# Two steps of a softplus move from ScalarE and VectorE to GpSimd in a selective-scan decoder layer

## The chip, the cores and the metric

The kernel runs on one NeuronCore of one Trainium2 chip. The metric is the device time of one execution in microseconds. Inputs are float32.

## The reference, cut to what matters

A pre-norm decoder layer on a batch of 8 sequences of 112 rows of 512 values: a selective-scan (Mamba) block, a cross-attention block and a quantised feed-forward block, each with a residual. The change lies in the first block, in `delta`.

```python
proj = hidden_states @ W_in + b_in
hidden, gate = jnp.split(proj, 2, axis=-1)
conv_out = jax.nn.silu(_causal_depthwise_conv(hidden, conv_w, conv_b))
dt_in, Bm, Cm = jnp.split(conv_out @ W_x, [DT_RANK, DT_RANK + N_], axis=-1)
delta = jax.nn.softplus(dt_in @ W_dt + b_dt)
# scan over t, for each channel d and state n, with A = -exp(a_log)
#   h = exp(delta * A) * h + (delta * conv_out) * B;   y = sum_n h * C
y = y + conv_out * d_param
y = y * jax.nn.silu(gate)
return y @ W_out + b_out
```

## The kernel before

The channels (1024) lie in 8 tiles of 128 partitions, the 112 time steps along the row, so a wide tensor of one sequence is 128 x 896. One sequence's scan is cut into 16 **units**, each of 2 channel tiles by 4 states (also 128 x 896). The sequences ("batches") are pipelined: while batch b is scanned, the projections, the convolution and the softplus of batch b+1 are made. Each engine runs its own hand-ordered list: `period` walks 16 **slots** per batch, the table `LAGS` says in which slot a unit gets its step on each engine (decay factors on ScalarE two slots after the unit's number, inputs on VectorE three, the scan on VectorE four, the multiplication with C on GpSimd four, the sum over states on TensorE six, the gate on VectorE nine), and `SLOTS` says in which slot the steps for batch b+1 come. Period 0 and the last two are written out; six run in a loop of two.

For each unit, ScalarE writes the factors `dA` in 8 activations (L1146). VectorE multiplies the inputs into `u` (L1440) and runs the scan (L1457). GpSimd multiplies the states `h` with C (L1015) and for 9 of 16 units also adds two halves (L1019). TensorE sums the states into `yb` (L1283). VectorE applies the gate (L1476). Once per group of four units VectorE makes `dtx = dt * conv` (L1427), which shows as `u<-dt,conv`. `u` and `dtx` lie in PSUM; everything else named here lies in SBUF, but for the matmul banks. `dA` is a ring of 4 units: ScalarE may write unit k's factors when the scan of unit k-4 is done.

The softplus of the next batch is made in seven wide steps. With z the argument, ScalarE makes e = exp(-|z|) (L1114 and L1116, in place of `hid`), then **one** = 1 + e into `dt` (L1120), and later ln(one) (L1125, in the place of e). VectorE makes **sum** = max(z, 0) + e (L1404, slot 14), **lost** = (one - 1) - sum (L1411, slot 15; it gives back what rounding 1 + e lost), and in slot 1 of the next period **softplus**: dt = ln(one) - lost (L1418). The semaphores are `exp_done`, `one_done`, `sum_done`, `lost_ready`, `ln_done` and `dt_ready`. GpSimd's list has waits that serve no data of its own (`after_shared`): ahead of the multiplication of unit 9 it waits for `sum_done`, ahead of unit 10 for `lost_ready` and the `dtx` of the third group after it, ahead of unit 12 for `dt_ready`, and ahead of one unit of four for a `dtx`.

Of the kernel before, what the change touches and what calls it, by code (L numbers as in the profile page):

```python
# [16 lines left out]
ALU = mybir.AluOpType  # L17
ACT = mybir.ActivationFunctionType
AX_X = mybir.AxisListType.X

P = 128
# [9 lines left out]

    z=12, parts=14, lost=15, res=15, last_res=11, sp=1,

# [725 lines left out]
def decoder_block(nc, x, ctx_kv, W_in, b_in, conv_w, conv_b, W_x, W_dt, b_dt, W_out, b_out, a_log, d_param,  # L759
                  wq, wk, wv, wo, w1, w2, out):  # L760
    B, L, DM = x.shape
# [4 lines left out]
    KD, CT = DM // P, DI // P  # L766
# [13 lines left out]
    with ExitStack() as top:  # L780
        def sem(name):
            return top.enter_context(nc.semaphore(name))
# [20 lines left out]
        with ExitStack() as ctx:  # L803
            def sb(name, shape, dt=F32):
                return ctx.enter_context(nc.sbuf_tensor(name, shape, dt))
# [22 lines left out]
            dt = [sb(f"dt{p}", [P, CT, L]) for p in range(2)]  # L828
            bc = [sb(f"bc{p}", [P, 2, N, L]) for p in range(2)]
            dtin = sb("dtin", [P, L])  # L830
            bcT = sb("bcT", [2 * N, L])
# [18 lines left out]
            vec_psum, vec_ready, a_exp, a_ready = sem("vec_psum"), sem("vec_ready"), sem("a_exp"), sem("a_ready")  # L850
            cleared = sem("cleared")
            conv_first, raw_gates = sem("conv_first"), sem("raw_gates")
            sums_open = sem("sums_open")
# [66 lines left out]
            with nc.Block() as block:  # L920
# [66 lines left out]
                def _(pool):  # L987
# [11 lines left out]
                    def after_shared(b, k):  # L999

                        if isinstance(b, int) and b == B - 1:
                            return
                        for slot, done in (("parts", sum_done), ("lost", lost_ready), ("sp", dt_ready)):
                            if k == (at[slot] - C_LAG - 1) % UNITS:
                                pool.wait_ge(done, b + 2)
                        if (k + C_LAG + 1 - INPUT_LAG) % UPC == 0:
                            ahead = k + C_LAG + 1 - INPUT_LAG
                            pool.wait_ge(dtx_ready, GROUPS * b + ahead // UPC + 1)

                    def outputs(b, p, k):  # L1010
# [10 lines left out]
                        i.then_inc(hc_ready, 1)  # L1021

                    def period(b, p, late, this, more):
                        for s in range(UNITS):
                            unit = unit_at(b, p, s, C_LAG, late, this)
                            if unit and not taken(unit[0], unit[2]):
                                outputs(*unit)
# [10 lines left out]
                def _(act):  # L1038
# [73 lines left out]
                    def exp_of(b, p):  # L1112
                        act.wait_ge(z_ready, 2 * b + 2)
                        nc.scalar.activation(e, z[:, :, :], ACT.Abs).then_inc(abs_done, 1)  # L1114
                        act.wait_ge(abs_done, b + 1)
                        nc.scalar.activation(e, e, ACT.Exp, scale=-1.0).then_inc(exp_done, 1)  # L1116
                        act.wait_ge(exp_done, b + 1)
                        due(act, dtx_ready, GROUPS * (b - 1))
                        due(act, dA_ready, UNITS * (b - 1))
                        nc.scalar.activation(dt[p][:, :, :], e, ACT.Identity, bias=1.0).then_inc(one_done, 1)  # L1120

# [74 lines left out]
                    keep_xp(0, yb[0][:, 0:L], yb[1][0:2 * N, 0:L])  # L1196
                    exp_of(0, 0)
                    ln_of(0, 0)
                    run(act, period)
# [178 lines left out]
                def _(dve):  # L1378
# [107 lines left out]
                    def period(b, p, late, this, more):  # L1486
                        for s in range(UNITS):
                            if this and s == at["sp"]:
                                softplus(b, p)
                            if more and s == at["parts"]:  # L1490
                                softplus_sum(b + 1)
                            if more and s == at["lost"]:
                                softplus_lost(b + 1, 1 - p)
                            unit = unit_at(b, p, s, INPUT_LAG, late, this)
# [85 lines left out]
```

## Time and profile before

| | |
|---|---|
| three runs | 827.96, 830.17, 830.50 us; median 830.17 |
| profiled execution | 826.82 us, span of its instructions 825.0 us |
| scan block | from the start to about 515 us of the span |
| the two later blocks | from there to the end; GpSimd has no work in them |
| period from one softplus to the next | 55.3 us, seven softplus windows in periods 0 to 6 |

An engine's row in a list in order of time reads: start, duration, engine, line, operation, output and inputs with shapes, count, and in brackets the idle time before it with the instruction that ended it. Successive instructions of one engine overlap at their edges, so the distance of their starts is a little less than the duration (0.98 us instead of 1.07 for a wide VectorE step).

### The profile page before, as it was taken

Reading aid. Unit: us, or ns where it says so; the run is one execution under the profiler, and the core shown is the slowest. Engines: PE = TensorE matmul, PEld = TensorE weight load, DVE = VectorE, ACT = ScalarE, POOL = GpSimd, SP = SyncE. Lnnn points to the kernel's source line nnn. Section 1 sums busy time; section 2 is a strip of 40 time slices with the busy share of each in tenths; the row PEclk is TensorE's granted clock in tenths of the full one; section 3 lists DMA queues with packets and bytes.
Section 4 is the critical chain, followed back from the end, with each engine's and each line's share of the span. In section 5 each row is a group of like instructions: output and inputs, shape, how many; then the busy total and the mean of one; then the engine's idle time right before and its main releaser. Section 6 shows DMA issues by size and latency. Waiting matters only on the chain. (4 is left out here: it accounts for less than half of the span.)

```text
span 825.0 us, 13874 instructions
## 1 busy us (share of the span) xinstructions
PE 721.6 (87%) x4812; PEld 611.1 (74%) x4812; DVE 619.4 (75%) x694; ACT 595.9 (72%) x1592; POOL 351.6 (43%) x210
## 2 busy tenths in 40 slices
PE   3888699898998998999986597997999999986995
PEld 3888599698796996987965355885889888754553
DVE  4558699999999999999999996314344454376983
ACT  1549999999999999999999871455333332258782
POOL 0416578688688696886886972000000000000000
PEclk9999899999999999999998689898999999998998
DMA  9730200201102002011026100991111001000101
GB/s 233 277 128 1 90 2 2 103 10 52 62 0 90 23 0 102 11 39 74 0 90 231 45 22 7 301 267 56 49 49 35 18 34 38 1 1 2 33 23 33
DMA packets 18499, 54.31 MB, mean 66 GB/s; under 512 B 2449, under 2 KB 3473, under 8 KB 16914
## 3 DMA queue, kind: packets, MB, share of 16 engines
q1 hardware_dynamic: 18450, 53.72, 19.6%
q8 instruction: 23, 0.38, 0.2%
q14 instruction: 26, 0.21, 0.1%
HBM read 48.32 MB, written 5.39 MB: 65 GB/s over the span
## 5 line engine op out<-in xcount | busy, mean ns | idle before, releaser
L1015 POOL TENSOR_TENSOR h<-h,bc 128x896 f32<-128x896 f32 x126 | 263.4, 2091 | 129.9 <-DVE h L1457 71.6
L1146 ACT ACTIVATE dA<-dt,a_neg 128x111 f32<-128x111 f32 x1024 | 292.5, 376 | 9.0 <-DVE h L1457 7.9
L1457 DVE TENSOR_TENSOR_SCAN h<-dA,u 128x896 f32<-128x896 f32 x128 | 257.2, 2010 | 11.7 <-ACT dA L1146 11.7
L1283 PE MATMUL yb<-h,ident 128*128 128x224 f32 x736 | 167.1, 375 | 28.9 <-POOL h L1019 13.4
L1283 PEld LDWEIGHTS yb<-h,ident 128*128 128x128 f32 x736 | 142.2, 202 | 46.9 <-issue 15.6
L1440 DVE TENSOR_TENSOR u<-u,bc 128x896 f32<-128x896 f32 x128 | 140.5, 1098 | 4.9 <-DVE u L1427 1.3
L1217 PE MATMUL pre<-hT,w_in 128*128 (+1 forms) x960 | 112.2, 277 | 3.3 <-DMA w_in<-in_L_attn_W_in_dram 3.0
L1217 PEld LDWEIGHTS pre<-hT,w_in 128*128 128x128 f32 x960 | 111.9, 194 | 3.7 <-issue 3.1
L1019 POOL TENSOR_TENSOR h<-h 128x448 f32<-128x448 f32 x70 | 79.3, 1133 | 5.5
L1294 PE MATMUL pre<-w_out,ym 128*112 128x512 f32 x128 | 58.3, 597 | 8.1 <-ACT z L1108 7.2
L1234 PE MATMUL pre<-hid,diag 128*128 128x112 f32 x512 | 59.8, 276 | 3.0 <-ACT hid L1057 3.0
L1234 PEld LDWEIGHTS pre<-hid,diag 128*128 128x128 f32 x512 | 58.8, 192 | 4.7 <-ACT hid L1057 4.7
L1294 PEld LDWEIGHTS pre<-w_out,ym 128*112 128x112 f32 x128 | 22.0, 177 | 34.8 <-issue 28.4
L675 PE MATMUL ob<-zT,wvT 128*128 128x112 f32 x256 | 33.8, 275 | 0.0
L739 PE MATMUL probb<-w2T,hqT 128*112 128x512 bf16 x128 | 30.7, 396 | 2.8 <-ACT hqT L434 2.8
L611 PE MATMUL kb<-hxT,hT 128*128 128x112 f32 x256 | 32.2, 286 | 0.7 <-DVE hxT L490 0.7
L611 PEld LDWEIGHTS kb<-hxT,hT 128*128 128x128 f32 x256 | 30.8, 200 | 1.2 <-DVE hxT L490 0.9
L675 PEld LDWEIGHTS ob<-zT,wvT 128*128 128x128 f32 x256 | 31.2, 192 | 0.0
L703 PE MATMUL probb<-woT,oT 128*112 128x512 f32 x64 | 30.6, 624 | 0.2 <-DVE oT L513 0.2
L283 PE MATMUL kb<-w1T,xqT 128*112 128x512 bf16 x128 | 30.3, 391 | 0.2 <-ACT xqT L261 0.2
L611 PE MATMUL kb<-qT,w_in 128*128 128x112 f32 x256 | 30.1, 276 | 0.0
L611 PEld LDWEIGHTS kb<-qT,w_in 128*128 128x128 f32 x256 | 29.2, 192 | 0.0
(186 smaller groups left out, 964.2 us busy)
## 6 DMA issues: line engine op xcount, KB each, us to landing
bc<-bc_dram SPq DMA_DIRECT2D x8, 1792.0 KB, 6.6
raw<-in_L_ffn_w_dram SPq DMA_DIRECT2D x2, 4096.0 KB, 29.5
w_in<-in_L_attn_W_in_dram SPq DMA_DIRECT2D x8, 512.0 KB, 6.8
hT<-in_ctx_dram SPq DMA_DIRECT2D x4, 750.0 KB
kv<-in_ctx_dram SPq DMA_DIRECT2D x4, 750.0 KB
w_out<-in_L_attn_W_out_dram SPq DMA_DIRECT2D x1, 2048.0 KB, 13.7
x_dram<-x SPq DMA_DIRECT2D x8, 224.0 KB, 2.3
xa<-x_dram SPq DMA_DIRECT2D x8, 224.0 KB, 7.9
```

The source lines that it names most:

```text
L611: i = nc.tensor.matmul(dst[:, m * L:(m + 1) * L], w[:, k, m * P:(m + 1) * P], src[:, k, :], start=(k == 0), stop=(k == KD - 1))
L675: i = nc.tensor.matmul(ob[:, m * L:(m + 1) * L], wvT[:, k, m * P:(m + 1) * P], zT[:, k, :], start=False, stop=(k == KD - 1))
L739: i = nc.tensor.matmul(outb[0:L, :], hqT[:, k, :], w2T[:, k, :], start=(k == 0), stop=(k == HT - 1))
L1015: i = nc.gpsimd.tensor_tensor(states, states, of_states(bc[p], 1, k), ALU.mult)
L1019: i = nc.gpsimd.tensor_tensor(states[:, :, 0:NU // 2, :], states[:, :, 0:NU // 2, :], states[:, :, NU // 2:NU, :], ALU.add)
L1146: i = nc.scalar.activation(dA[:, k % RA, (c * NU + n) * L + 1:(c * NU + n + 1) * L], dt[p][:, ct, 1:L], ACT.Exp, scale=a_neg[:, ct, state: ...
L1217: i = nc.tensor.matmul(dst[:, c * L:(c + 1) * L], w_in[:, k, (first + c) * P:(first + c + 1) * P], turned(b, k), start=(k == 0), stop=(k = ...
L1234: i = nc.tensor.matmul((pre1, pre0)[half][:, c * L:(c + 1) * L], diag[:, k, 4 * half + c, :], hid[:, 4 * half + c, k:k + L], start=(k == 0 ...
L1283: i = nc.tensor.matmul(yb[g % 2][:, 0:NC * L].rearrange("p (c t) -> p c t", c=NC), ident[:, :], h[:, k % RH, :, n, :], start=False, skip_g ...
L1294: i = nc.tensor.matmul(pre0[0:L, :], y[p][:, c, :], w_out[:, c, :], start=(c == 0), stop=(c == CT - 1))
L1440: nc.vector.tensor_tensor(u[:, k % RU, 0:NC * NU * L].rearrange("p (c n t) -> p c n t", c=NC, n=NU), dtx.unsqueeze(2).broadcast_to([P, NC, ...
L1457: nc.vector.tensor_tensor_scan(states, dA[:, k % RA, :], u[:, k % RU, 0:NC * NU * L], 0.0, ALU.mult, ALU.add).then_inc(scan_done, 1)
```

## The change

ScalarE no longer makes one (but for the first batch, where the code stays in the prologue), and VectorE no longer makes lost in the loop. GpSimd gets three instructions per batch: `one_of` (dt = e + 1), `err_of` (a new tile, err = dt - 1) in slot 13 ahead of unit 9, and `lost_of` (z = err - z) in slot 14 ahead of unit 10. GpSimd's wait for `lost_ready` ahead of unit 10 goes.

```diff
-    z=12, parts=14, lost=15, res=15, last_res=11, sp=1,
+    z=12, parts=14, one=13, lost=14, res=15, last_res=11, sp=1,
...
+            err = sb("err", [P, CT, L])
...
-                        for slot, done in (("parts", sum_done), ("lost", lost_ready), ("sp", dt_ready)):
+                        for slot, done in (("parts", sum_done), ("sp", dt_ready)):
...
+                    def one_of(b, p):
+
+                        pool.wait_ge(exp_done, b + 1)
+                        due(pool, dtx_ready, GROUPS * (b - 1))
+                        due(pool, dA_ready, UNITS * (b - 1))
+                        pool.sem_inc(one_seen, 1)
+                        nc.gpsimd.tensor_scalar(dt[p][:, :, :], e, 1.0, None, ALU.add).then_inc(one_done, 1)
+
+                    def err_of(b, p):
+
+                        pool.wait_ge(one_done, b + 1)
+                        due(pool, lost_ready, b)
+                        pool.sem_inc(one_seen, 1)
+                        nc.gpsimd.tensor_scalar(err[:, :, :], dt[p][:, :, :], 1.0, None, ALU.subtract).then_inc(err_done, 1)
+
+                    def lost_of(b):
+
+                        pool.wait_ge(sum_done, b + 1)
+                        pool.wait_ge(err_done, b)
+                        nc.gpsimd.tensor_tensor(z[:, :, :], err[:, :, :], z[:, :, :], ALU.subtract).then_inc(lost_ready, 1)
+
                     def period(b, p, late, this, more):
                         for s in range(UNITS):
+                            if more and s == at["one"]:
+                                one_of(b + 1, 1 - p)
+                                err_of(b + 1, 1 - p)
+                            if more and s == at["lost"]:
+                                lost_of(b + 1)
                             unit = unit_at(b, p, s, C_LAG, late, this)
...
                         nc.scalar.activation(e, e, ACT.Exp, scale=-1.0).then_inc(exp_done, 1)
-                        act.wait_ge(exp_done, b + 1)
-                        due(act, dtx_ready, GROUPS * (b - 1))
-                        due(act, dA_ready, UNITS * (b - 1))
-                        nc.scalar.activation(dt[p][:, :, :], e, ACT.Identity, bias=1.0).then_inc(one_done, 1)
...
-                            if more and s == at["lost"]:
-                                softplus_lost(b + 1, 1 - p)
```

GpSimd's list in the loop, before, from unit 9 (first multiplication) to unit 12 (last); `h<-h,bc` is a multiplication with C, `h<-h` the addition of halves:

```order
L1005 REGISTER_ALU [waits scan_done]
L1015 TENSOR_TENSOR h<-h,bc 128x896 [waits sum_done]
L1013 REGISTER_ALU
L1008 REGISTER_ALU [waits lost_ready,scan_done]
L1015 TENSOR_TENSOR h<-h,bc 128x896 [waits dtx_ready]
L1013 REGISTER_ALU
L1015 TENSOR_TENSOR h<-h,bc 128x896 [waits scan_done]
L1018 REGISTER_ALU
L1019 TENSOR_TENSOR h<-h 128x2x224 [waits prod_done]
L1013 REGISTER_ALU
L1015 TENSOR_TENSOR h<-h,bc 128x896 [waits dt_ready,scan_done]
```

The same stretch after, from one to the addition of unit 11:

```order
L1032 TENSOR_SCALAR dt<-hid 128x896 [waits dA_ready,exp_done,dtx_ready]
L1039 TENSOR_SCALAR err<-dt 128x896 [waits one_done,lost_ready]
L1016 REGISTER_ALU
L1018 TENSOR_TENSOR h<-h,bc 128x896 [waits sum_done,scan_done]
L1045 TENSOR_TENSOR z<-err,z 128x896 [waits err_done,sum_done]
L1016 REGISTER_ALU
L1011 REGISTER_ALU [waits scan_done]
L1018 TENSOR_TENSOR h<-h,bc 128x896 [waits dtx_ready]
L1016 REGISTER_ALU
L1018 TENSOR_TENSOR h<-h,bc 128x896 [waits scan_done]
L1021 REGISTER_ALU
L1022 TENSOR_TENSOR h<-h 128x2x224 [waits prod_done]
```

Three instructions come in ahead of unit 10, and the wait for `lost_ready` ahead of it is gone, while unit 10 keeps its wait for `dtx_ready`.

VectorE's list in the loop, before, from sum (`z<-z,hid`) through the inputs of unit 11 and the scan of unit 10 (`h<-dA,u`) to lost (`z<-dt,z`) and the next `dtx`:

```order
L1404 SCALAR_TENSOR_TENSOR z<-z,hid 128x896 [waits exp_done]
L1440 TENSOR_TENSOR u<-u,bc 128x896 [waits scan_done]
L1453 REGISTER_ALU
L1457 SCALAR_TENSOR_TENSOR h<-dA,u 128x896 [waits nsum_done,u_done,dA_ready]
L1411 SCALAR_TENSOR_TENSOR z<-dt,z 128x896 [waits sum_done,one_done]
L879 REGISTER_ALU
L1427 TENSOR_TENSOR u<-dt,conv 128x2x112 [waits u_done]
```

The same stretch after:

```order
L1431 SCALAR_TENSOR_TENSOR z<-z,hid 128x896 [waits exp_done]
L1467 TENSOR_TENSOR u<-u,bc 128x896 [waits scan_done]
L1480 REGISTER_ALU
L1484 SCALAR_TENSOR_TENSOR h<-dA,u 128x896 [waits nsum_done,u_done,dA_ready]
L882 REGISTER_ALU
L1454 TENSOR_TENSOR u<-dt,conv 128x2x112 [waits u_done]
```

The step lost has left the list, so `dtx` follows the scan of unit 10 directly.

## Rows read from the trace of the kernel before

**Rows 1.** The page's busy times (us, share of the span, instructions) by engine:

```profile
PE 721.6 (87%) x4812; PEld 611.1 (74%) x4812; DVE 619.4 (75%) x694; ACT 595.9 (72%) x1592; POOL 351.6 (43%) x210
```

**Rows 2.** Stretches from exp to exp: length, busy us by engine, clock, DMA share, GB/s:

```profile
153.95:209.28 55.33, 52.21 (x350) 46.53 (x349) 54.43 (x44) 54.93 (x173) 43.42 (x25) 1.00 0.12 43
209.28:264.63 55.35, 52.06 (x349) 46.42 (x348) 54.42 (x44) 54.95 (x174) 43.41 (x25) 1.00 0.12 42
```

**Rows 3.** VectorE in order of time around one softplus: start, duration, instruction, idle before:

```profile
207.07 2.01 DVE L1457 TENSOR_TENSOR_SCAN h<-dA,u 128x896 f32<-128x896 f32 x1
209.32 1.09 DVE L1404 SCALAR_TENSOR_TENSOR z<-z,hid 128x896 f32<-128x896 f32 x1 [0.24 <-ACT hid L1116]
...
213.26 1.06 DVE L1411 SCALAR_TENSOR_TENSOR z<-dt,z 128x896 f32<-128x896 f32 x1
214.24 0.39 DVE L1427 TENSOR_TENSOR u<-dt,conv 128x224 f32<-128x224 f32 x1
214.66 1.10 DVE L1440 TENSOR_TENSOR u<-u,bc 128x896 f32<-128x896 f32 x1
...
219.62 2.01 DVE L1457 TENSOR_TENSOR_SCAN h<-dA,u 128x896 f32<-128x896 f32 x1
221.55 1.07 DVE L1418 TENSOR_TENSOR dt<-hid,z 128x896 f32<-128x896 f32 x1
```

**Rows 4.** ScalarE in order of time, the same stretch:

```profile
208.33 0.95 ACT L1116 ACTIVATE hid<-hid 128x896 f32<-128x896 f32 x1
209.32 0.96 ACT L1120 ACTIVATE dt<-hid 128x896 f32<-128x896 f32 x1
210.18 2.32 ACT L1146 ACTIVATE dA<-dt,a_neg 128x111 f32<-128x111 f32 x8
```

**Rows 5.** GpSimd in order of time, one addition of halves:

```profile
227.79 1.13 POOL L1019 TENSOR_TENSOR h<-h 128x448 f32<-128x448 f32 x1
```

**Rows 6.** VectorE in order of time, the dtx during that addition and what follows:

```profile
228.51 0.67 DVE L1427 TENSOR_TENSOR u<-dt,conv 128x224 f32<-128x224 f32 x1
229.39 1.10 DVE L1440 TENSOR_TENSOR u<-u,bc 128x896 f32<-128x896 f32 x1 [0.21 <-DVE u L1427]
```

**Rows 7.** GpSimd in order of time, its last multiplication in the scan block:

```profile
503.76 2.07 POOL L1015 TENSOR_TENSOR h<-h,bc 128x896 f32<-128x896 f32 x1 [5.68 <-DVE h L1457]
```

**Rows 8.** VectorE in order of time, a product of two SBUF tensors near that end:

```profile
505.63 1.15 DVE L1464 TENSOR_TENSOR h<-h,bc 128x896 f32<-128x896 f32 x1
```

**Rows 9.** GpSimd in order of time around the softplus at 209 us, units 8 to 12:

```profile
206.20 2.09 POOL L1015 TENSOR_TENSOR h<-h,bc 128x896 f32<-128x896 f32 x1
210.49 2.10 POOL L1015 TENSOR_TENSOR h<-h,bc 128x896 f32<-128x896 f32 x1 [2.20 <-DVE z L1404]
214.71 2.10 POOL L1015 TENSOR_TENSOR h<-h,bc 128x896 f32<-128x896 f32 x1 [2.12 <-DVE u L1427]
218.36 2.08 POOL L1015 TENSOR_TENSOR h<-h,bc 128x896 f32<-128x896 f32 x1 [1.55 <-DVE h L1457]
220.52 1.13 POOL L1019 TENSOR_TENSOR h<-h 128x448 f32<-128x448 f32 x1
```

**Rows 10.** Groups by line, GpSimd's operations with at most one input (mean ns last):

```profile
L990 POOL TENSOR_SCALAR_AFFINE_SELECT ident<-ident 128x128 f32<-128x128 f32 x1 | 0.3, 293 | 0.2 <-POOL ident L988 0.2
L988 POOL MEMSET ident<- 128x128 f32 x1 | 0.2, 204 | 0.3 <-POOLq L1570 0.3
```

**Rows 11.** ScalarE from 242.9 us, the factors of unit 6 after one earlier activation:

```profile
242.78 2.61 ACT L1146 ACTIVATE dA<-dt,a_neg 128x111 f32<-128x111 f32 x9
```

**Rows 12.** VectorE in order of time, two scans (units 2 and 9) of the next period:

```profile
239.85 2.01 DVE L1457 TENSOR_TENSOR_SCAN h<-dA,u 128x896 f32<-128x896 f32 x1
...
262.39 2.01 DVE L1457 TENSOR_TENSOR_SCAN h<-dA,u 128x896 f32<-128x896 f32 x1
```

**Rows 13.** ScalarE in order of time, the exp at the end of that period:

```profile
263.68 0.95 ACT L1116 ACTIVATE hid<-hid 128x896 f32<-128x896 f32 x1
```

**Rows 14.** VectorE in order of time, the sum of the second softplus window:

```profile
153.98 1.09 DVE L1404 SCALAR_TENSOR_TENSOR z<-z,hid 128x896 f32<-128x896 f32 x1 [1.15 <-ACT hid L1116]
```

More of the change, by code:

```diff
@@ L851, in decoder_block @@
             cleared = sem("cleared")
+            err_done = sem("err_done")
+            one_seen = sem("one_seen")
             conv_first, raw_gates = sem("conv_first"), sem("raw_gates")
@@ L1197, in _ @@
                     exp_of(0, 0)
+                    act.wait_ge(exp_done, 1)
+                    nc.scalar.activation(dt[0][:, :, :], e, ACT.Identity, bias=1.0).then_inc(one_done, 1)
                     ln_of(0, 0)
```

## The prediction

> **What bounds the kernel now.** I read the page's busy table first: GpSimd is busy 351.6 us of 825, VectorE 619.4, ScalarE 595.9 [rows 1], so over the span GpSimd has room. The table by stretches says more. From exp to exp of two successive batches it is 55.3 us; in it ScalarE is busy 54.9 us, VectorE 54.4 and GpSimd 43.4 [rows 2]. In the scan block two engines are full at once, and a microsecond taken from one alone buys nothing: both have to give. The change takes one wide step from each, seven times.
>
> The list in order of time shows which of the two leads. The scan of unit 9 ends at 207.07 + 2.01 = 209.08 us, and VectorE sits idle 0.24 us until sum starts at 209.32, released by exp [rows 3], which ended at 208.33 + 0.95 = 209.28 [rows 4]. ScalarE leads by a quarter of a microsecond per period; VectorE has that much slack. Call 209.08 here, and its like in every period, A: the moment at which VectorE is ready for sum. All times below count from A. Softplus, the step that closes the window, ends at 221.55 + 1.07 = 222.62 [rows 3], which is A + 13.54.
>
> **A third resource.** The two rows that decide this case are a `dtx` (product of two SBUF tensors) that starts at 228.51 while GpSimd adds halves from 227.79 to 228.92. It lasts 0.67 us instead of 0.39 [rows 3] and ends 0.26 us after GpSimd's addition, and the next step of VectorE starts 0.47 us after it [rows 5, 6]. The same is seen for a wide step: a product that starts at 505.63, while GpSimd multiplies until 505.83, ends at 506.78, 0.95 us after GpSimd [rows 7, 8]. So a VectorE step with two SBUF inputs does not read while a GpSimd step reads; it starts when that one has ended. I call what they share the port. The scan and `u` don't show it, their second input being in PSUM. This agrees with the Trainium skill, "SBUF — State Buffer", section "Who interferes with whom": a VectorE instruction with two SBUF inputs and a GpSimd instruction that reads SBUF exclude each other, and the one that starts second waits for the whole of the other. By that rule the three new GpSimd steps speak against this change, whose steps sum, `dtx` and softplus all have two SBUF inputs.
>
> **The change part by part.** ScalarE: one goes. Exp starts at 208.33 and the next factors at 210.18 [rows 4]; without one they follow exp 0.86 us after its start, as they now follow one. That is 0.99 us per period off ScalarE's path: 55.34 - 0.99 = 54.35. The first batch keeps its one in the prologue: nothing there.
>
> VectorE: lost goes from the place between 213.26 and 214.24 [rows 3], 0.98 us. With no wait at all VectorE would need 55.34 - 0.24 - 0.98 = 54.1 us, a quarter less than ScalarE. If nothing came in return, ScalarE would set the end and seven windows would give 7 x 0.99 = 6.9 us.
>
> GpSimd: one, err and lost come in. Lost is a subtraction of two 128x896 tensors, the shape of the multiplication: 2.09 us [rows 9], 2.17 with the handover of 0.08 that follows (sum ends at 210.41, the multiplication starts at 210.49 [rows 3, 9]). One and err have a single input, and the trace has no such step at this size. Bounds: the multiplication of 896 columns takes 2.09 us and the addition of 448 takes 1.13 [rows 9], so a column costs 2.14 ns and an instruction 0.17 us besides. The 128-column select with one input takes 0.293 us, the fill without input 0.204 [rows 10]; less 0.17 that is 0.96 and 0.27 ns per column, or 1.03 and 0.41 us for 896. The upper end is the two-input step, 2.09. I take T = 1.0, from the select, which reads one tensor as these do. As an estimate from the Trainium skill, "GPSIMD Engine Reference", section "Elementwise — side-by-side cycle accounting", a port-bound body takes 1.03 cycles per element at 1.2 GHz, or 0.77 us for 896; a tight loop's best case of 1.8 cycles makes 1.34; no row here shows either at this size. With the 0.17 above these would put T at 0.94 or 1.5, and the sum below at -0.1 or +1.0 us per window.
>
> Now the window, with everything that needs the port in a row. First its start. VectorE can't be arbitrarily late against ScalarE: the factors of unit 6 start at 242.78 + 0.28 = 243.06 [rows 11] and need the scan of unit 2, which ends at 239.85 + 2.01 = 241.86 [rows 12]; ScalarE has 1.20 us to spare. From these two points it is 21.57 us to the end of exp (264.63 [rows 13]) and 22.54 to the end of the scan of unit 9 (264.40 [rows 12]). So once VectorE is the later one and ScalarE waits for it there, exp ends at A - 0.96. GpSimd ends unit 8 at 206.20 + 2.09 = 208.29, A - 0.79 [rows 9], so one starts at about A - 0.74, ahead of sum. Then, each behind the other on the port: one 1.00, sum 1.00 (0.95 and a little), err 1.08, unit 9 2.17, `dtx` 0.30, lost 2.17, unit 10 2.17, unit 11 2.17, its addition 1.13, softplus 1.06. Together 14.25 us, ending at A + 13.51. Before it was A + 13.54.
>
> That is the forecast: the port takes over. VectorE's freed 0.98 us is spent waiting at sum (0.3), at `dtx` (0.3) and above all at softplus (0.7), and ScalarE's 0.99 becomes a wait for the scan. Two points in the row I had to choose. `Dtx` reaches the port at about A + 4.25 (sum's start 0.31, then 213.26 - 209.32 = 3.94 [rows 3]), unit 9 leaves it at 4.43: `dtx` gets in ahead of lost by 0.2 us. Softplus would be ready at 4.81 + 6.92 = A + 11.73 (from the end of `dtx` at 214.63 to the end of the scan at about 221.55 [rows 3]), unit 11's multiplication ends at 11.32: softplus comes behind the addition, by 0.4 us. Seven windows at -0.03 make -0.2 us. The first one has no such lag and costs more, but VectorE's wait of 1.15 us at the second sum [rows 14] takes most of that up. Nothing else becomes late: ln needs one some 8 us after exp, and the last factors of a window have over a microsecond behind softplus. The profiled execution took 826.8 us against a median of 830.2 in the runs; -0.2 on either is 826.6 and 830.0.
>
> **Rivals.**
>
> *Faster.* Either T is at 0.8, just long enough that `dtx` still comes in first: two steps 0.2 shorter, 0.4 x 7 = 2.8 us, 827.2. Or GpSimd's handovers are 0.15 us longer each than I count, unit 11's multiplication ends when softplus is already waiting, and softplus takes the port ahead of the addition: it then ends at about A + 12.9, 0.65 x 7 = 4.5 us, 825.6. The full 6.9 us (823.3) needs a port that is free, against [rows 6, 8]. Chance 0.27.
>
> *Slower, by the order at lost.* Between unit 9 and lost nothing is waited for, so GpSimd may go on without letting VectorE in; and with T under 0.8, or if single-input steps don't hold the port, unit 9 ends ahead of `dtx`. Lost then goes first. `Dtx` ends at 6.98 instead of 4.81, the scan of unit 11 3.65 us later (as from 214.63 to 218.28, when unit 11 starts on GpSimd [rows 3, 9]) at 10.6, unit 11 and its addition until 14.0, softplus until 15.06: 1.5 us per window, 7 x 1.5 = 10.5, 840.5. With a port that single-input steps leave free it is 0.5 per window, 833.7. The change takes away exactly the wait that kept GpSimd off the port until `dtx`. Chance 0.2.
>
> *Slower, by T.* The forecast turns at T = 1.0. Each 0.1 us more costs 0.2 per window; it shows from T = 1.2 (+2.8 us), and at 1.5 it is 7.0 us, 837.0. Against it stands the select's row. Chance 0.13.
>
> **How the numbers follow.** Forecast of no change 0.40, faster 0.27, slower 0.20 + 0.13. A measurement of this kernel can tell about 0.3%, 2.5 us, from no change. The likeliest case holds 827.5 to 832.5. Cases of both signs hold most of the chance, so the range goes on to the better part of each: 825 (softplus ahead of the addition) to 838 (T of 1.5, or lost first in most windows). Below lies only the free port, above only lost first in every window or a T beyond 1.5.
>
> **What would show it.** One and err as GpSimd steps with their durations, for T; sum, `dtx` (the one at unit 12) and softplus on VectorE with durations above 1.09, 0.39 and 1.07 us, for the waits at the port; the order of `dtx` and lost; idle time on ScalarE ahead of the factors of units 3 and 6, released by a scan. From sum to sum 55.3 us would be the forecast, 54.4 the free port, 56 and more one of the slower cases. The forecast is wrong if those VectorE steps keep their old durations.

## The result, and the profile after

The changed kernel takes 833.8 us in the median of nine runs (833.05 to 838.01), the kernel before 827.67 (825.51 to 830.5). The ratio is 1.0085, with a 95% interval of 1.0071 to 1.0100: slower, where no change was forecast. (The forecast counted from 830.17, the median of the first three runs of the kernel before, which are among these nine.) The profiled execution took 833.71 us, its span is 831.9.

The busy table of the changed kernel, to set beside [rows 1]:

```profile
PE 723.6 (87%) x4812; PEld 611.0 (73%) x4812; DVE 625.6 (75%) x687; ACT 590.3 (71%) x1585; POOL 410.3 (49%) x231
```

GpSimd has 58.7 us more. ScalarE has 5.6 us less, most of the 6.9 (7 x 0.99) that the forecast took off its path. VectorE lost seven wide steps and yet is busy 6.2 us longer: its steps wait while they count as busy. The windows from one sum to the next (columns: start:end, length, busy time and instructions of each engine, granted TensorE clock, DMA share, GB/s), beside [rows 2]:

```profile
97.38:155.43 58.05, 50.53 (x335) 46.83 (x336) 55.25 (x42) 54.26 (x174) 51.77 (x28) 0.92 0.09 33
155.43:211.83 56.40, 52.20 (x350) 46.53 (x349) 55.25 (x43) 54.11 (x173) 51.77 (x28) 1.00 0.09 35
211.83:268.30 56.47, 52.14 (x349) 46.48 (x348) 55.30 (x44) 54.18 (x174) 51.77 (x28) 1.00 0.13 48
```

A period was 55.3 us and is 56.4. GpSimd's busy time rose from 43.4 to 51.8 us, by 8.4 where 4.2 were forecast (T + T + 2.17). Its list in the third window, in order of time, shows where (compare [rows 9]):

```profile
212.05 3.22 POOL L1032 TENSOR_SCALAR dt<-hid 128x896 f32<-128x896 f32 x1 [1.45 <-ACT hid L1145]
215.49 2.46 POOL L1039 TENSOR_SCALAR err<-dt 128x896 f32<-128x896 f32 x1 [0.21 <-POOL dt L1032]
217.91 2.08 POOL L1018 TENSOR_TENSOR h<-h,bc 128x896 f32<-128x896 f32 x1
219.95 2.09 POOL L1045 TENSOR_TENSOR z<-err,z 128x896 f32<-128x896 f32 x1
221.99 5.00 POOL L1018 TENSOR_TENSOR h<-h,bc 128x896 f32<-128x896 f32 x2
```

Err takes 2.46 us, and one 3.22, of which 0.76 is a wait for sum. T was taken as 1.0. The last row holds units 10 and 11; unit 10 alone runs from 221.99 to 224.08, and unit 11 then takes 2.95 us, as it waits for softplus. The multiplication of unit 9 began 1.17 us after sum's start before (210.49 against 209.32); now it begins 6.04 after (217.91 against 211.87). VectorE's steps of the same window (compare [rows 3, 6]):

```profile
211.87 1.09 DVE L1431 SCALAR_TENSOR_TENSOR z<-z,hid 128x896 f32<-128x896 f32 x1 [0.49 <-ACT hid L1145]
...
215.80 0.87 DVE L1454 TENSOR_TENSOR u<-dt,conv 128x224 f32<-128x224 f32 x1
...
223.59 1.44 DVE L1445 TENSOR_TENSOR dt<-hid,z 128x896 f32<-128x896 f32 x1
...
230.93 1.63 DVE L1454 TENSOR_TENSOR u<-dt,conv 128x224 f32<-128x224 f32 x1
```

Sum goes first and one waits for it. `Dtx` (0.87 instead of 0.39), softplus (1.44 instead of 1.07) and the next `dtx` (1.63 instead of 0.67) all wait for GpSimd. Softplus starts during unit 10, gets the port when that ends, and goes ahead of unit 11. Against [rows 3, 6] VectorE's balance is: idle ahead of sum +0.25, lost -0.98, waits +0.48 +0.37 +0.96, together +1.08. From sum to sum it was 55.35 (209.32 to 264.67) and is 56.39: +1.04. So the balance closes, but it doesn't say what is cause: VectorE is again idle ahead of sum, for exp, so ScalarE is late too. ScalarE's rows around mix, the convolution's outputs that lead to z, and TensorE's ahead of them:

```profile
235.82 2.33 ACT L1171 ACTIVATE dA<-dt,a_neg 128x111 f32<-128x111 f32 x8 [0.54 <-DVE h L1484]
238.06 1.05 ACT L1093 ACTIVATE z<-pre,vec 128x112 f32<-128x112 f32 x4
240.68 1.09 ACT L1093 ACTIVATE z<-pre,vec 128x112 f32<-128x112 f32 x4 [1.57 <-PE pre L1261]
```

```profile
216.68 1.68 PE L1310 MATMUL yb<-h,ident 128*128 128x224 f32 x8
220.04 1.78 PE L1310 MATMUL yb<-h,ident 128*128 128x224 f32 x8 [1.68 <-POOL h L1018]
221.66 7.29 PE L1244 MATMUL pre<-hT,w_in 128*128 x64
...
232.59 3.72 PE L1261 MATMUL pre<-hid,diag 128*128 128x112 f32 x32
```

TensorE works its list in order. The sum of unit 9's states stands ahead of the projections for the next batch (`pre<-hT,w_in`). It finds GpSimd's product 1.68 us late, and the projections and the convolution (`pre<-hid,diag`) move back with it. The same rows before:

```profile
214.14 3.19 PE L1283 MATMUL yb<-h,ident 128*128 128x224 f32 x16
217.16 7.29 PE L1217 MATMUL pre<-hT,w_in 128*128 x64
...
237.09 1.09 ACT L1064 ACTIVATE z<-pre,vec 128x112 f32<-128x112 f32 x4 [0.18 <-PE pre L1234]
```

The projections began 7.84 us after sum's start and now begin 9.79 after; ScalarE's wait in mix grew from 0.18 to 1.57 us. Over the stretch from 88 to 490 us the waits (waiting engine and line, releaser, us in total, times, longest) are, before and then after:

```profile
ACT z L1064 <- PE pre L1234: 1.4, 6, 0.5
ACT dA L1146 <- DVE h L1457: 7.3, 10, 1.0
```

```profile
ACT z L1093 <- PE pre L1261: 11.0, 6, 3.2
ACT dA L1171 <- DVE h L1484: 10.0, 15, 1.2
```

Two explanations stood against each other: the **port** (VectorE's waits give back what was taken from it) and **lateness** (unit 9 comes 5 us later, TensorE's order carries that to ScalarE).

### The profile page after: what moved, and what is told of

The parts are those of the page before. It is cut to its first block and busy times, and to the rows that moved or that the text cites. A ratio compares the mean times of both kernels' runs of the same rounds, so it can differ in the third digit from the quotient of the medians.

```text
span 831.9 us, 13895 instructions
## 1 busy us (share of the span) xinstructions
PE 723.6 (87%) x4812; PEld 611.0 (73%) x4812; DVE 625.6 (75%) x687; ACT 590.3 (71%) x1585; POOL 410.3 (49%) x231
## 5 line engine op out<-in xcount | busy, mean ns | idle before, releaser
L1018 POOL TENSOR_TENSOR h<-h,bc 128x896 f32<-128x896 f32 x126 | 268.8, 2138 | 64.1 <-DVE h L1484 49.8
L1310 PE MATMUL yb<-h,ident 128*128 128x224 f32 x736 | 170.2, 377 | 37.0 <-POOL h L1018 20.0
L1244 PE MATMUL pre<-hT,w_in 128*128 (+1 forms) x960 | 114.2, 280 | 2.1 <-DMA w_in<-in_L_attn_W_in_dram 1.7
L1244 PEld LDWEIGHTS pre<-hT,w_in 128*128 128x128 f32 x960 | 114.1, 197 | 2.5 <-issue 1.8
L611 PE MATMUL kb<-hxT,hT 128*128 128x112 f32 x256 | 30.5, 278 | 0.7 <-DVE hxT L490 0.7
L1032 POOL TENSOR_SCALAR dt<-hid 128x896 f32<-128x896 f32 x7 | 22.6, 3223 | 14.3 <-ACT hid L1145 14.3
```

The costliest lines, as they stand in the source:

```text
L611: i = nc.tensor.matmul(dst[:, m * L:(m + 1) * L], w[:, k, m * P:(m + 1) * P], src[:, k, :], start=(k == 0), stop=(k == KD - 1))
L1018: i = nc.gpsimd.tensor_tensor(states, states, of_states(bc[p], 1, k), ALU.mult)
L1244: i = nc.tensor.matmul(dst[:, c * L:(c + 1) * L], w_in[:, k, (first + c) * P:(first + c + 1) * P], turned(b, k), start=(k == 0), stop=(k = ...
L1310: i = nc.tensor.matmul(yb[g % 2][:, 0:NC * L].rearrange("p (c t) -> p c t", c=NC), ident[:, :], h[:, k % RH, :, n, :], start=False, skip_g ...
```

## The experiments

Ratios are to the kernel before, in brackets the 95% interval; its median was between 827.5 and 828.2 in all of them. "Period" is from sum to sum in the third window. Line numbers shift a little between kernels. Five kernels leave out part of the softplus (nothing on GpSimd and its variant without sum, the one without err, a quarter and half of the width): they tell what a step costs and are no candidates.

### What a one-input step costs on GpSimd, by itself

In the kernel before, GpSimd makes probe steps one after the other in the prologue, on tiles not yet in use:

```diff
+ memset x2; tensor_scalar(po[:, f:, :], pa[:, f:, :], 1.0, None, add) for f in (0, 4, 6)
+ tensor_tensor(po, pa, pb, subtract); tensor_tensor(po, pa, <one column of pb>, add); tensor_copy(po, pa)
```

> The kernel before, with GpSimd steps put in at 30 us, where it is idle and VectorE reads nothing from SBUF but by chance: fill (896 columns), a constant added to one tensor at 896, 448 and 224 columns, a subtraction of two tensors, an addition with a broadcast column, a copy (896 each). Theory 'slow by itself': the one-input step takes 2.4 to 2.5 us at 896 columns alone too, about 2.6 ns per column, so 1.3 at 448. Theory 'slow by contention': alone it takes about 1.0 us, as the prediction took it, and the 2.46 and 3.22 us of the changed kernel are waits for VectorE. The whole time is not what this run is for.

GpSimd's list; the first TENSOR_SCALAR row holds the three widths, which took 2.50, 1.38 and 0.92 us (896, 448 and 224 columns):

```profile
29.28 0.85 POOL L1037 MEMSET dt<- 128x896 f32 x1
...
31.00 4.96 POOL L1042 TENSOR_SCALAR gate<-dt 128x896 f32<-128x896 f32 x3
36.05 2.07 POOL L1045 TENSOR_TENSOR gate<-dt,conv 128x896 f32<-128x896 f32 x1
38.20 1.68 POOL L1048 TENSOR_TENSOR gate<-dt,conv 128x896 f32<-128x896 f32 x1
39.94 0.93 POOL L1051 COPY gate<-dt 128x896 f32<-128x896 f32 x1
```

The steps were not quite alone, against the expectation: VectorE's normalisation ran beside it until 35.74 us and was slowed (last section). In the kernels below, where one or err ran without a wait, they took 0.77, 1.33 and 2.46 us for 224, 448 and 896 columns, a straight line of 2.5 ns per column. So adding a constant is slow by itself: dearer than the subtraction of two tensors (2.07), and 2.7 times the copy (0.93). The "upper end" of the prediction, 2.09, was none.

### Nothing on GpSimd

```diff
-nc.gpsimd.tensor_scalar(dt[p][:, :, :], e, 1.0, None, ALU.add).then_inc(one_done, 1)
+pool.sem_inc(one_done, 1)                      # err and lost likewise
-nc.scalar.activation(e, dt[p][:, :, :], ACT.Ln)
+nc.scalar.activation(e, e, ACT.Ln, bias=1.0)   # not for the first batch
```

> The changed kernel without GpSimd's three steps: the semaphores are counted up in their places, ln is taken of e + 1 inside the activation, and the correction is left out, so the later batches get another dt. ScalarE and VectorE have the lists of the changed kernel. If the two freed steps are worth what the prediction's upper bound says, it takes 54.4 us from sum to sum and 6.9 us less than before, about 821. If something else than GpSimd's work holds the loop (the handover of semaphores, TensorE), it stays above 824.

820.98 us, 0.9922 [0.9893, 0.9952], period 54.47. The 6.9 us that the prediction gave to a free port are there: 7.2 between the medians (828.17 to 820.98), 6.5 by the ratio. A variant that drops sum as well:

```diff
+scalar_tensor_tensor(out=dt[p][:, :, :], in0=z[:, :, :], scalar=0.0, in1=e, op0=ALU.max, op1=ALU.add)   # softplus; no sum
```

> The softplus of all batches but the first without one, sum and lost: ScalarE takes ln(e + 1) with the 1 as its bias, VectorE makes max(z, 0) + ln in one step; the rounding correction is left out, so dt differs in its last places. GpSimd gets nothing. It tells what the two wide steps are worth when nothing comes in their place, with VectorE relieved of two. Theory (ScalarE sets the period once VectorE is faster, 54.35): 54.3 to 54.5, no different from the run without GpSimd's steps, 820 to 822. Rival (VectorE and ScalarE share the end): each period a further 0.3 to 1 us shorter, 814 to 819.

820.83 us, 0.9904 [0.9881, 0.9928]. A second wide step off VectorE alone changes nothing further: that agrees with the forecast's reading that ScalarE sets the period once the port is free.

### Taking lateness away: TensorE's sums one slot later

```diff
-LAGS = (2, 3, 4, 4, 6, 9)
+LAGS = (2, 3, 4, 4, 7, 9)
```

> The changed kernel with TensorE's sums over states (and ScalarE's skip terms) one slot later, so that the projections of the next batch no longer stand behind the sum of unit 9 in TensorE's list. GpSimd and VectorE keep their lists. Lateness by way of TensorE: ScalarE's wait for the convolution goes and VectorE's own waits at the port (dtx 0.5, softplus 0.4, next dtx 1.0 more than before) remain: 55.9 us per period, 3 us won, about 830.5. If the waits of TensorE are a consequence and not a cause, the time stays within 1 us of 833.8.

828.23 us, 1.001 [0.9993, 1.0027], period 55.63: 5.6 of the 6.1 us are gone (833.8 to 828.23, of 833.8 to 827.67), and ScalarE's wait in mix fell from 11.0 to 0.7 us. The control, the same edit in the kernel before:

> The kernel before with one number changed: TensorE's sums over states come one slot later (sum lag 7 instead of 6). It tells whether that setting is a gain of its own or only repairs the changed kernel. Theory (GpSimd's lateness reaches the hid projections through TensorE's order; before, GpSimd was not late): nothing to repair, ScalarE's wait ahead of mix was 1.4 us in the whole trace and goes, period 55.2 to 55.4, time 826 to 829, no change. Rival (the sums were in the way of the projections in the kernel before as well): period 54.9 or less, 824 or less; then the later sums are worth something by themselves and e6 hid a loss.

827.88 us, 0.9998 [0.998, 1.0016], no change. (ScalarE's wait in mix did not go there but rose from 1.4 to 4.4 us, against the expectation, so the setting is no gain of its own.) Lateness through TensorE's order is thereby shown to carry most of the loss: without it the changed kernel is as fast as before. It isn't shown to act alone, for the edit also moves the meetings at the port: VectorE's waits there were 1.81 us in the window (0.48 + 0.37 + 0.96) and are 1.62 (0.43 at sum, 1.19 at softplus). So the gain came out larger than the 3 us that I had expected from the wait in mix. That the kernel is not faster than before is the port's doing. VectorE and GpSimd with the later sums:

```profile
209.07 1.52 DVE L1431 SCALAR_TENSOR_TENSOR z<-z,hid 128x896 f32<-128x896 f32 x1
...
220.72 2.26 DVE L1445 TENSOR_TENSOR dt<-hid,z 128x896 f32<-128x896 f32 x1
```

```profile
208.71 2.46 POOL L1032 TENSOR_SCALAR dt<-hid 128x896 f32<-128x896 f32 x1 [0.34 <-ACT hid L1145]
...
217.90 4.14 POOL L1018 TENSOR_TENSOR h<-h,bc 128x896 f32<-128x896 f32 x2
222.11 1.87 POOL L1022 TENSOR_TENSOR h<-h 128x448 f32<-128x448 f32 x1
```

Sum starts behind one, and loses 0.43 us. Softplus is ready at 220.72 and ends at 222.98, 0.94 after the multiplication of unit 11 (217.90 + 4.14 = 222.04): by the measure of [rows 7, 8] it waited for that multiplication, and the addition (1.87 instead of 1.13) then waited for it. I first read this as a wait for the addition and moved that to unit 12:

```diff
-halved=(0, 2, 3, 4, 6, 7, 11, 13, 15),
+halved=(0, 2, 3, 4, 6, 7, 12, 13, 15),     # with LAGS (2, 3, 4, 4, 7, 9)
```

> The changed kernel with the sums one slot later, and with GpSimd's addition of halves moved from unit 11 to unit 12, so that GpSimd, after unit 11's multiplication, waits for softplus before it touches the port again. Theory (what is left of the loss with the later sums is VectorE's wait at softplus, 2.26 us instead of 1.07, because the addition got the port first): softplus takes 1.1 us, sum still 1.5, period 55.65 - 1.2 = 54.45, time 828.2 - 8 = 820 to 823. Rival (any work that GpSimd does in the window comes back as a wait somewhere, since the port is full): softplus is short but the next dtx, gate or sum takes the 1.2 us back, period 55.3 or more, 827 or more.

831.94 us, 1.0045 [1.0027, 1.0062], period 55.96. Softplus still takes 2.27 us, from 222.07 to 224.34, 0.95 after unit 11's multiplication (219.25 + 4.14 = 223.39), and the next `dtx` now waits too (1.00). My reading fell: softplus waits for unit 11's multiplication, whether the addition follows it or not. Without any addition at unit 11:

> As the run with the addition at unit 12, but unit 11's addition is left out and nothing put in its place: TensorE sums the four states of unit 11 itself. GpSimd has 1.13 us less per period. Theory (order at softplus counts, not the sum of GpSimd's work): like the run with unit 12 within 0.2 us per period, 820 to 823. Rival (sum of GpSimd's work): 1 us per period better than that run. TensorE has 4 more products per period, which could show as a wait of the gate for a sum, 0.5 us per period at most.

826.74 us, 0.9982 [0.9965, 0.9999]: softplus 1.45, mix late again (7.6 us in all). The same two edits without the change:

> The kernel before with the sums one slot later and without GpSimd's addition at unit 11: the control for the run of the changed kernel in this setting (826.7). If the change is worth something there, this control stays at 827 to 829 (ScalarE and VectorE set its period, and neither is touched); if that run owed its 0.2 per cent to the setting, this one is at 825 to 827 as well.

830.54 us, 1.0016 [0.9993, 1.0039]. In that setting the change is worth something (1.0016 without it, 0.9982 with it), though barely more than can be measured.

### Parts of the change

```diff
+pool: one_of only; VectorE's softplus_lost back in slot 15        # one alone
+ScalarE: one behind exp again; pool: err_of and lost_of           # lost alone
```

> One half of the change: GpSimd makes one, VectorE keeps lost in its old slot, GpSimd keeps its wait for it. ScalarE is freed by 0.99 us per period, VectorE is not, and GpSimd has 2.45 us more. VectorE sets the period: 55.1 plus a wait of about 0.4 at sum behind one, 55.5 to 55.7, so 1 to 3 us more than before, 829 to 831. If GpSimd's length alone counted, 2.45 of its 7.0 us would cost a third of the change, 830.

> The other half: ScalarE keeps one, GpSimd makes err and lost (4.5 us). ScalarE led the kernel before by 0.24 us per period and keeps its list, so nothing can be won beyond 0; lateness: unit 9 comes out 2.4 us later than before, which TensorE's list still absorbs, so the time stays at that of before, 828 to 829. Port: dtx meets unit 9 and softplus the addition of unit 11, VectorE's 0.98 us are given back, 828 to 831.

One alone: 828.56 us, 1.0022 [1.0000, 1.0043]. ScalarE's freed microsecond buys nothing here; VectorE, which is not idle ahead of sum, sets the period, and sum's wait of 0.43 us (1.52 instead of 1.09) is part of it. Lost alone: 831.59, 1.0058 [1.0039, 1.0076]. `Dtx` takes 1.78 us there, from 213.12 to 214.90, behind unit 9 (212.55 to 214.63), and softplus 1.29: 1.61 us of waits against the 0.98 that VectorE is freed of.

```diff
-nc.gpsimd.tensor_scalar(err[:, :, :], dt[p][:, :, :], 1.0, None, ALU.subtract).then_inc(err_done, 1)
+pool.sem_inc(err_done, 1)     # lost = one + sum, softplus adds
```

> The changed kernel without err: lost is taken from one and added instead of subtracted, so dt differs in the later batches; one and lost stay as they are. GpSimd has 2.46 us less per window. Lateness: unit 9 comes 2.5 us earlier, ScalarE's wait for the convolution goes, 3 us or more are won, below 831. Port: dtx now meets the multiplication of unit 9 and waits 1.5 us instead of 0.5, softplus waits 0.6, so VectorE needs 56.5 us per period and the time stays at 833 to 835.

824.02 us, 0.9951 [0.9928, 0.9973], period 54.71. With one step of 2.46 us less, mix is on time (1.4 us in all, as before), sum waits 0.4 us and softplus 0.2: without err the change would have been a gain.

```diff
-tensor_scalar(dt[p][:, :, :], e, 1.0, None, ALU.add)
+tensor_tensor(dt[p][:, :, :], e, unit0[:, :, :].broadcast_to([P, CT, L]), ALU.add)   # err likewise; unit0 holds 1.0
```

> The changed kernel with one and err written as two-input steps against a broadcast column of ones, which took 1.68 us in the probe instead of 2.45. Output as in the changed kernel. Lateness: GpSimd is 1.5 us shorter per window and unit 9 comes 1.5 us earlier, so most of ScalarE's wait for the convolution (1.6 us of 56.4) goes, and the loop falls to 55.0 to 55.4 us, 825 to 828. Port: a two-input step holds the port for its whole 1.7 us, where the one-input step let dtx in after 0.9 us, so dtx waits longer, and the time stays at 832 or more.

832.33 us, 1.0063 [1.0042, 1.0084]. Both steps are shorter, 1.69 us (err takes 2.28 in most windows, as it waits for sum), and mix waits 3.4 us in all instead of 11.0, yet little is gained, for now each holds the port to its end:

```profile
209.72 1.69 POOL L1036 TENSOR_TENSOR dt<-hid,unit 128x896 f32<-128x896 f32 x1 [0.33 <-ACT hid L1149]
```

```profile
210.06 2.29 DVE L1435 SCALAR_TENSOR_TENSOR z<-z,hid 128x896 f32<-128x896 f32 x1
```

Sum ends at 212.35, 0.94 us after the whole of one (211.41). With the one-input form it ended 1.88 us after one's *start* (210.59 - 208.71), so that, less the same 0.95, it could begin to read 0.93 us into a step of 2.46: the time that the copy takes. `Dtx` beside err in the changed kernel says the same: it ended at 216.67, which less the 0.26 of [rows 5, 6] is 0.92 us after err's start. In these kernels a one-input step of 896 columns thus holds the port for its first 0.9 us and a two-input one all the time. The broadcast form also shows that the port alone can cost as much: in this window VectorE is not idle ahead of sum and ScalarE does not wait in mix, yet sum, `dtx` (1.00) and softplus (1.29) wait 2.0 us together, and the kernel is 0.6% slower than before.

```diff
-z=12, parts=14, one=13, lost=14, res=15
+z=12, parts=14, one=14, lost=15, res=15     # one and err behind unit 9
```

> The changed kernel with one and err behind unit 9 instead of ahead of it (slot 14), and lost behind unit 10 (slot 15). GpSimd's work is the same. Theory 'lateness': unit 9 comes out 5 us late on GpSimd, TensorE waits for it ahead of the projections of the next batch, and ScalarE waits 1.6 us per period for the convolution; with unit 9 first that wait goes, and about 0.5 us per period is won, up to VectorE's own limit, 3 us in all, 831. Theory 'port': VectorE's waits at dtx and softplus set the period, they only change places, and the time stays within 1.5 us of 833.8.

840.08 us, 1.0156 [1.0123, 1.0190]. The wait in mix is gone here as well, but lost comes so late that softplus is idle 1.08 us for it and then takes 2.97. The lateness was not removed, only passed on.

### The length of the one-input steps, dialled

One and err over 2 and over 4 of the 8 channel tiles (ScalarE takes ln(e + 1) directly):

```diff
+nc.gpsimd.tensor_scalar(dt[p][:, 0:n, :], e[:, 0:n, :], 1.0, None, ALU.add)     # n = 2, n = 4; err likewise
```

> The changed kernel with GpSimd's one and err over 2 of the 8 channel tiles (224 of 896 columns), which alone took 0.92 us each, about the 1.0 that the prediction used; ScalarE takes the logarithm of e + 1 with the 1 as its bias, so no engine waits for what is left out; the rest of err keeps old values and dt differs. It asks whether the size of T was the only wrong term. If it was (all of GpSimd's steps stand in one row on the port), the row is as forecast: sum waits 0.3, softplus 0.7, period 55.1 to 55.4, 825 to 828. If the row itself was wrong as well (a one-input step holds the port for a part of its time only, and the order at TensorE counts, where a unit 9 that is only 2 us late does no harm): sum and dtx wait under 0.2, softplus under 0.5, no wait ahead of mix beyond 0.3, period 54.5 to 54.9, 821 to 824.

> The same over 4 of 8 channel tiles (448 columns, 1.38 us each alone). By the row on the port, 0.4 us more for each of the two steps than forecast: 0.76 us per period above it, period 55.9 to 56.1, 830 to 833. By the other account: unit 9 ends about 1 us later than with a quarter; mix waits 0.3 to 0.8 us, period 54.7 to 55.3, 822 to 827.

A quarter (one 0.99, err 0.97 us in the mean, about the prediction's T; 0.77 and 0.97 in the third window): 830.53 us, 1.0029 [1.0012, 1.0046]. Half (1.45 and 1.33): 824.16, 0.9941 [0.992, 0.9962]. **Longer steps, and faster.** Both accounts had it the other way. The quarter's rows say why:

```profile
209.04 2.07 POOL L1022 TENSOR_TENSOR h<-h,bc 128x896 f32<-128x896 f32 x1
211.08 2.09 POOL L1049 TENSOR_TENSOR z<-err,z 128x896 f32<-128x896 f32 x1
```

```profile
211.28 2.14 DVE L1459 TENSOR_TENSOR u<-dt,conv 128x224 f32<-128x224 f32 x1
```

Unit 9 is done at 211.11, `dtx` is ready 0.2 us later, and by then lost has the port: `dtx` takes 2.14 us. That is the order of the rival "slower, by the order at lost", under its condition that T is below 0.8 or that one-input steps don't hold the port; the window costs 0.40 us more than before (55.75 against 55.35), near the 0.5 that it gave for a free port and far from its 1.5. Five of the seven windows go this way. In the first two one waited for sum (1.55 and 1.53 us), unit 9 came later, and `dtx` (1.09) got in ahead of lost. With half the width unit 9 runs from 211.39 to 213.48, `dtx` (212.89, 0.84 us) is let in ahead of lost, and unit 9 is not yet late enough to disturb TensorE (ScalarE waits 1.1 us in mix in all).

Two kernels that compute everything, sharing the steps out: GpSimd has one, err and lost for n channel tiles, ScalarE one and VectorE lost for the rest.

```diff
+nc.gpsimd.tensor_tensor(z[:, 0:n, :], err[:, 0:n, :], z[:, 0:n, :], ALU.subtract)             # n = 4, n = 5
+nc.scalar.activation(dt[p][:, n:, :], e[:, n:, :], ACT.Identity, bias=1.0)
+nc.vector.scalar_tensor_tensor(out=z[:, n:, :], in0=dt[p][:, n:, :], scalar=1.0, in1=z[:, n:, :], ...)   # slot 15
```

> The whole computation, with the three steps shared out: GpSimd makes one, err and lost for 4 of the 8 channel tiles, ScalarE makes one and VectorE makes lost for the other 4. By the account that the two partial runs gave (a one-input step of 448 columns takes 1.34 us, lets sum in after 0.06 us and leaves unit 9 late by 3 us instead of 5): ScalarE and VectorE are freed of 0.5 us each instead of 0.98, dtx still waits 0.45 us, softplus finds the port free; VectorE needs 55.34 - 0.24 - 0.5 + 0.5 = 55.1, ScalarE 54.85: period 54.9 to 55.2, 824 to 827, a little faster than before. Rival (the shorter lost flips the order, dtx comes behind lost, 1.1 us more): period 55.6 or more, 829 or more.

> The same with 5 of 8 channel tiles on GpSimd. Its steps are 0.3 us longer each, ScalarE and VectorE are freed of 0.6 us each. By the account: dtx waits the same 0.45 us, softplus up to 0.5 us for the addition of unit 11, mix not at all: period 54.8 to 55.3, 823 to 827, within 2 us of the run with 4 tiles. Rival (GpSimd's work in the window sets the end from here on): softplus waits a microsecond, period 55.5 or more, 828 or more.

Four tiles: 833.75 us, 1.0062 [1.0044, 1.0080]. Five: 826.12, 0.9980 [0.9964, 0.9997]. For four the expectation failed and its rival came: VectorE's half lost is ready at 214.46, while unit 9 runs (212.96 to 215.04), takes 1.06 us (with five tiles, 336 columns took 0.48), and `dtx` behind it then meets GpSimd's lost and takes 1.33. With five, sum goes ahead of one, VectorE's part of lost and `dtx` both slip in late in err (0.48 and 0.39 us), and only softplus waits. This and the one without unit 11's addition are the fastest here that compute everything, both 0.2% below the kernel before with intervals that end just short of 1.

The same window in six kernels, VectorE's steps in us:

| | idle ahead of sum | sum | lost | dtx | softplus | next dtx | period |
|---|---|---|---|---|---|---|---|
| before | 0.24 | 1.09 | 1.07 | 0.39 | 1.07 | 0.67 | 55.35 |
| after | 0.49 | 1.09 | - | 0.87 | 1.44 | 1.63 | 56.39 |
| later sums | - | 1.52 | - | 0.37 | 2.26 | 0.67 | 55.63 |
| a quarter of the width | - | 1.07 | - | 2.14 | 1.07 | 0.67 | 55.75 |
| half the width | - | 1.15 | - | 0.84 | 1.28 | 0.67 | 54.75 |
| nothing on GpSimd | 0.42 | 1.09 | - | 0.38 | 1.06 | 0.68 | 54.47 |

Summing a row's differences from the first (lost at 0.98) gives its period within 0.11 us. Each version has its wait, and which step has it depends on who reaches the port a few tenths of a microsecond earlier.

## Why the prediction was wrong

- **The step that failed: "I take T = 1.0, from the select, which reads one tensor as these do."** It measured 2.46 us in the kernel and 2.50 alone, above the upper bound of 2.09. The bound rested on a one-input step being no dearer than a two-input one; the probe shows the reverse for arithmetic with a constant. The select of [rows 10] is near the copy instead (less the 0.17 us for an instruction, 0.96 and 0.85 ns per column). The prediction's second estimate, 0.94 or 1.5 us, falls short as well.
- **"Nothing else becomes late" failed with it.** I followed the two waits that GpSimd's list shows and VectorE's steps, but not who consumes unit 9. The product came 4.9 us later after sum's start, and TensorE's list has that sum ahead of the next batch's projections. Moving the sums one slot back returned 5.6 of 6.1 us. The forecast's own row could have pointed there: with T at its upper bound of 2.09 it starts unit 9 at A + 4.52 (-0.74 + 2.09 + 1.00 + 2.17) instead of A + 1.41, some 3 us late, and TensorE had about as much room (4.9 us of lateness made it wait 1.68).
- **The price of a longer T was wrong too.** By "each 0.1 us costs 0.2 per window" 2.46 us would have cost 2.9 per window, 20 us in seven. It cost 1.04. The row put everything that needs the port one behind the other, one and err with their whole duration. But they hold it for 0.9 us each, so sum and `dtx` did not wait for their ends; and softplus, which the row had behind unit 11 and its addition (2.17 + 1.13), came ahead of both. It ended at A + 13.65 (A is 211.38 in the third window), only 0.11 us later than before; nearly all of the loss, 0.96 us, came behind it, at the next `dtx`. That the time lies inside the range is luck: two errors of opposite sign. And the curve isn't a line: 0.9 us slower, 1.34 faster, 2.46 slower.
- **The port itself** is as described for two-input steps: `dtx`, softplus and the next `dtx` took 0.48, 0.37 and 0.96 us longer. But the wait forecast at sum (0.3) fell on one (0.76): the forecast had VectorE late and ScalarE waiting for it, while in the trace ScalarE, held up in mix, released sum and one at once, and sum went first. And the largest wait is at the next `dtx`, which the forecast did not name. The Trainium skill, "SBUF — State Buffer", section "Who interferes with whom", calls the shared pair an exclusive lock and says of VectorE's two-port modes that whoever issues first gets it for the whole instruction; the prediction took that for two-input steps too. The 1.69 us step of the broadcast form agrees (sum ended 0.94 us after its end); the one-input step of 2.46 us does not, it let sum in after 0.93.
- **What was freed** was sized right: 6.9 us forecast, 6.5 to 7.2 measured with nothing on GpSimd (by the interval, 4 to 9); that ScalarE's part alone buys nothing agrees with one moved alone, 1.0022, though sum's wait of 0.43 us is in that time.
- **The rivals.** "Slower, by T" has the sign and the cause that came, at a chance of 0.13, though not its price or its path. "Slower, by the order at lost" did not occur here, `dtx` being let in during err, 2 us ahead of unit 9; but with steps near the T that I had taken it is what occurred in five windows of seven (2.14 us at `dtx`; 1.0029). What T of exactly 1.0 would give is not shown: `dtx` missed its turn in the third window by 0.17 us, with steps of 0.77 and 0.97. The forecast let `dtx` "in ahead of lost by 0.2 us", a margin smaller than what its terms were known to.
- **The named signs**: from sum to sum 56.4 us, "56 and more one of the slower cases"; idle time ahead of ScalarE's factors, 10.0 us in 15 waits against 7.3 in 10; VectorE's steps above 0.39 and 1.07, but sum not above 1.09.

## What to carry to other kernels

A step moved to an engine with room must be timed there in its exact form, since the nearest row of the same number of inputs can be off by a factor of 2.5. Then follow what that engine now delivers late through the list of every engine that consumes it in order, down to the work that merely stands behind the consumer. Where a forecast hangs on two steps reaching a shared port within some tenths of a microsecond, the time need not follow a duration smoothly, as the three widths show, and both orders belong in the range.

## What the runs showed of the hardware that I had not expected

- GpSimd: tensor plus constant, 896 columns, 2.46 to 2.50 us; 448 columns 1.33, 224 columns 0.77; 896 columns with the constant as a broadcast operand 1.68; two tensors 2.07; copy 0.93; fill 0.85. The Trainium skill, "GPSIMD Engine Reference", section "Engine selection", puts two-input elementwise work there at about twice VectorE's time and one-input work at roughly line rate; the two tensors agree (2.07 us against 1.07 for softplus on VectorE) and so does the copy (0.93 us), the addition of a constant does not.
- The wait goes both ways: one took 3.22 us where sum had the port first, 2.46 where it had not.
- VectorE's normalisation in the prologue, with a single tensor and two columns as input, also slowed beside GpSimd's probe steps; which of its inputs waits is not shown. Its group before and with the probe (busy us, mean ns):

```profile
L1398 DVE TENSOR_SCALAR h<-h,mv,rstd 112x512 f32<-112x512 f32 x7 | 3.3, 546 | 1.9 <-ACT rstd L1045 1.9
```

```profile
L1418 DVE TENSOR_SCALAR h<-h,mv,rstd 112x512 f32<-112x512 f32 x7 | 6.7, 1026 | 1.9 <-ACT rstd L1064 1.9
```
